# A second norm's root in two halves, later transposes, and other banks and halves for the last expert

**Trace summary.** How to read it: one execution, slowest core, us unless ns; L and a number is a source line. 1 busy time by engine, 2 the same in 40 slices (tenths; PEclk the granted TensorE clock), 3 DMA queues, 4 the chain that set the end, 5 groups by cost and what they waited for, 6 DMA issues and landing times.

```text
span 395.9 us, 5803 instructions; the slowest of 8 cores (394.2 to 395.9 us)
## 1 busy us (share of the span) xinstructions
PE 366.5 (93%) x1828; PEld 200.9 (51%) x1828; DVE 319.9 (81%) x501; ACT 155.4 (39%) x187; POOL 62.0 (16%) x48
## 2 busy tenths in 40 slices
PE   1397999999998999899999998999999999999995
PEld 0342444685787678782344743444454444444441
DVE  2767899959999999999977988988876666666566
ACT  2536625475340052642045466566722222222220
POOL 0110110000000133100024606754410000000000
PEclk9999999999999999999999999999999999999999
DMA  7996245100000001304904501531000200000002
GB/s 202 295 311 149 73 93 138 30 0 2 0 2 0 1 2 31 129 2 113 290 6 107 140 23 53 162 107 54 2 2 1 105 3 0 2 1 0 2 0 108
DMA packets 17097, 27.09 MB, mean 68 GB/s; under 512 B 3109, under 2 KB 8357, under 8 KB 16810
## 3 DMA queue, kind: packets, MB, share of 16 engines
q1 hardware_dynamic: 16130, 23.30, 19.6%
q0 software_dynamic: 640, 3.28, 3.9%
q10 hardware_dynamic: 296, 0.12, 0.1%
HBM read 22.96 MB, written 2.10 MB: 63 GB/s over the span
## 4 chain that ended last, share of the span: by engine, by line
PE 59%; DVE 23%; issue 9%; POOL 3%; ACT 3%; DMA 2%; DVEq 1%; SPq 0%; ACTq 0%; POOLq 0%
PE ps L390 16%; PE ps L391 16%; PE ps L392 16%; PE ps L556 5%; DVE xres L1341 2%; DVE prod L1065 2%; DMA x_sb<-in_x 2%; DVE y_parts L1147 2%; PE ps L416 1%; POOL y L1412 1%; PE ps L570 1%; PE ps L440 1%; PE ps L466 1%; POOL rstd L1422 1%; ACT up L712 1%
## 5 line engine op out<-in xcount | busy, mean ns | idle before, releaser
L1341 DVE SCALAR_TENSOR_TENSOR xres<-ps,pick,xres 128x512 f32<-128x512 f32 x128 | 86.8, 741 | 0.3 <-DVE rstd L901 0.3
L466 PE MATMUL ps<-z,fwd 128*128 128x256 f32 x256 | 56.8, 381 | 2.1 <-DVE prod L1069 1.4
L846 ACT ACTIVATE relu<-ps,b 128x512 f32<-128x512 f32 x32 | 22.0, 687 | 91.9 <-PE ps L392 91.9
L1327 DVE TENSOR_TENSOR hid_lo<-relu,hid_hi 128x512 f16<-128x512 f32 x32 | 26.2, 820 | 38.7 <-ACT hid_hi L849 38.7
L466 PEld LDWEIGHTS ps<-z,fwd 128*128 128x128 f32 x256 | 48.1, 190 | 10.4 <-issue 4.0
L390 PE MATMUL ps<-ht_hi,w_hi 128*128 128x512 f16 (+1 forms) x136 | 49.8, 366 | 0.1
L391 PE MATMUL ps<-ht_lo,w_hi 128*128 128x512 f16 (+1 forms) x136 | 49.8, 366 | 0.0
L392 PE MATMUL ps<-ht_hi,w_lo 128*128 128x512 f16 (+1 forms) x136 | 49.8, 366 | 0.0
L390 PE MATMUL ps<-w_hi,hid_hi 128*128 128x512 f16 x128 | 48.5, 379 | 0.8 <-DVE xres L1341 0.6
L392 PE MATMUL ps<-w_hi,hid_lo 128*128 128x512 f16 x128 | 48.5, 379 | 0.0
L391 PE MATMUL ps<-w_lo,hid_hi 128*128 128x512 f16 x128 | 48.5, 379 | 0.0
(11 more groups left out here) (181 smaller groups left out, 554.0 us busy)
## 6 DMA issues: line engine op xcount, KB each, us to landing
wst<-in_w1t SPq DMA_DIRECT2D x8, 512.0 KB, 4.3
wst<-in_w2t SPq DMA_DIRECT2D x8, 512.0 KB, 4.0
x_sb<-in_x SPq DMA_DIRECT2D x8, 256.0 KB, 7.5
inw_f<-in_in_w SPq DMA_DIRECT2D x2, 1024.0 KB, 11.3
decay<-in_decay SPq DMA_DIRECT2D x4, 512.0 KB, 13.0
xres<-in_x SPq DMA_DIRECT2D x8, 256.0 KB, 8.2
out<-xres SPq DMA_DIRECT2D x8, 256.0 KB, 2.4
inw_f<-in_in_w SPq DMA_DIRECT2D x2, 512.0 KB, 8.8
```

The source lines that it names most:

```text
L466: last = mm(o, fwd[:, at, :], z[Z_OF[kind, h]][:, pos, src, :], start=src == 0, stop=src == 1)
L846: fn(relu[n % 2][:, :], bank(B_HID[n % 3]), ACT.Relu, bias=b1[:, n % NE:n % NE + 1]).then_inc(h_r, 1)
L1327: tt(hid_lo[n % NHB][:, :], relu[n % 2][:, :], hid_hi[n % NHB][:, :], ALU.subtract).then_inc(h_l, 1)
L1341: stt(x1, bank(B_ACC + t), pick[m][:, t * NE + e:t * NE + e + 1], x1, ALU.mult, ALU.add).then_inc(o_d, 1)
```

**Timings so far.**

- time, median of 3 runs: 418.02 us (396.96 to 449.07)
- the three runs: 396.96, 449.07, 418.02 us
- profiled execution, span of the slowest core: 395.9 us (no own time is listed for it; the nearest of the runs is 396.96 us)
- spans of the 8 cores: 394.2 to 395.9 us
- PE busy: 366.5 us (93%)
- DVE busy: 319.9 us (81%)
- ACT, POOL busy: 155.4 us (39%), 62.0 us (16%)
- chain that ended last: PE 59%, DVE 23%, issue 9%, POOL 3%, ACT 3%, DMA 2%

**Computes.**

```python
x = x + hyena(layernorm(x), ...)           # ends in y @ out_w + out_b
xf = layernorm(x)                          # the "second norm"
prob = softmax(xf @ router_w.T + router_b)
mask = top 4 of the 16 blocks of each token
h = relu(where(mask, xf @ w1_block.T + b1_block, 0))
x = x + sum over blocks of where(mask, h, 0) @ w2_block.T + b2
```

**Patch.** The root for the first chunk is taken for tiles 0 and 1, then for tiles 2 and 3, with the residual and statistics of tile 2 between the power's issue and its use and those of tile 3 behind the first two normalisations. POOL takes its splits of weight pieces 1 and 2 behind the two powers. The transposes of the second chunk move from experts 3, 5, 7, 9 to 4, 6, 8, 10. The output of the last block goes to banks 0 to 3 instead of 4 to 7. In that block tile 3's product, add and store are done in two halves of 256 columns, the second in bank 4.

```diff
--- before.py
+++ after.py
@@ -297,7 +297,7 @@
                 eng.wait_ge(pt_d, NHALF * NPAIR)
 
 
-        PLAN = dict(norm=2, transpose=3)
+        PLAN = dict(norm=2, transpose=4)
         ROUTE_AT, TOP_AT = 11, 11
         NB, AHEAD = NCH * NE, 2
         EARLY_W = 3
@@ -305,6 +305,16 @@
 
         B_RO, B_XT, B_HID, B_ACC = (7, 2), 2, (0, 1, 3), 4
         OP_BANK, FIRST_XT = (0, 1, 6, 7, 4, 5, 2, 3), (0, 1, 6, 7)
+
+        def out_bank(n, t, part):
+
+            if n < NB - 1:
+                return bank(B_ACC + t)
+            return bank(B_ACC if part else t)
+
+        def out_parts(n, t):
+
+            return [slice(0, D // 2), slice(D // 2, D)] if (n, t) == (NB - 1, NTT - 1) else [slice(0, D)]
 
         def xn_h(m, t):
             return xn2[t if m == 0 else t % 2]
@@ -377,9 +387,10 @@
                 load_piece(i)
             for n in range(NT):
                 m, t = divmod(n, NTT)
-                sp.wait_ge(o_d, (m * NE + NE - 1) * NTT + t + 1)
-                sp.dma_start(out[n * P:(n + 1) * P, :], xres[:, n, :]).then_inc(o_st, 16)
-            sp.wait_ge(o_st, 16 * NT)
+                for i, cs in enumerate(out_parts(m * NE + NE - 1, t)):
+                    sp.wait_ge(o_d, (m * NE + NE - 1) * NTT + t + 1 + i)
+                    sp.dma_start(out[n * P:(n + 1) * P, cs], xres[:, n, cs]).then_inc(o_st, 16)
+            sp.wait_ge(o_st, 16 * (NT + 1))
 
         @block.tensor
         def _(pe):
@@ -612,9 +623,12 @@
                     if n == 0 and B_ACC + t == B_RO[0]:
                         pe.wait_ge(ro_ev, 1)
                     ts = slice(t * P, (t + 1) * P)
-                    wait(pe, o_d, (n - 1) * NTT + t + 1 if n else 0)
-                    mm3(bank(B_ACC + t), (hid_hi[i][:, ts], hid_lo[i][:, ts]), (w2_hi[:, e, :], w2_lo[:, e, :]),
-                        True, True).then_inc(f2, 1)
+                    wait(pe, o_d, (n - 1) * NTT + t + 1 if 0 < n < NB - 1 else 0)
+                    for part, cs in enumerate(out_parts(n, t)):
+                        if part:
+                            pe.wait_ge(o_d, (n - 1) * NTT + 1)
+                        mm3(out_bank(n, t, part)[:, cs], (hid_hi[i][:, ts], hid_lo[i][:, ts]), (w2_hi[:, e, cs], w2_lo[:, e, cs]),
+                            True, True).then_inc(f2, 1)
 
             pe.wait_ge(pt_d, 2 * NPAIR)
             pe.wait_ge(ob_l, 1)
@@ -1333,20 +1347,30 @@
                     dve.wait_ge(pk_d, m + 1)
                 for t in range(NTT):
                     x1 = xres[:, m * NTT + t, :]
-                    dve.wait_ge(f2, n * NTT + t + 1)
                     if e == 0:
                         dve.wait_ge(xr_b2, m * NTT + t + 1)
                     else:
                         dve.wait_ge(o_d, (n - 1) * NTT + t + 1)
-                    stt(x1, bank(B_ACC + t), pick[m][:, t * NE + e:t * NE + e + 1], x1, ALU.mult, ALU.add).then_inc(o_d, 1)
-
-
-            for t in range(NTT):
+                    for i, cs in enumerate(out_parts(n, t)):
+                        dve.wait_ge(f2, n * NTT + t + 1 + i)
+                        stt(x1[:, cs], out_bank(n, t, i)[:, cs], pick[m][:, t * NE + e:t * NE + e + 1], x1[:, cs], ALU.mult, ALU.add) \
+                            .then_inc(o_d, 1)
+
+
+            def residual_stats(t):
                 residual(0, t, OP_BANK[t])
                 stats_h(t)
-            aggregate(slice(0, NTT), st2_t, mv2, st2, ag2)
-            inverse_root(slice(0, NTT), mv2, rs2_t, nw2, ag2, rs2, 0)
-            for t in range(NTT):
+
+            for t in range(2):
+                residual_stats(t)
+            aggregate(slice(0, 2), st2_t, mv2, st2, ag2)
+            inverse_root(slice(0, 2), mv2, rs2_t, nw2, ag2, rs2, 0, lambda: residual_stats(2))
+            for t in range(2):
+                norm_h(0, t)
+            residual_stats(3)
+            aggregate(slice(2, NTT), st2_t, mv2, st2, ag2)
+            inverse_root(slice(2, NTT), mv2, rs2_t, nw2, ag2, rs2, 1)
+            for t in range(2, NTT):
                 norm_h(0, t)
             dve.wait_ge(rw_h, 1)
             stt(rw_lo[:, :, :].rearrange("p k n -> p (k n)"), rw_f[:, :, :].rearrange("p k n -> p (k n)"), SW,
@@ -1375,7 +1399,7 @@
                         stats_h(NTT + 2 * n + k)
                 if n == 1:
                     aggregate(slice(NTT, NT), st2_t, mv2, st2, ag2)
-                    inverse_root(slice(NTT, NT), mv2, rs2_t, nw2, ag2, rs2, 1, lambda: low_hidden(AHEAD + 2))
+                    inverse_root(slice(NTT, NT), mv2, rs2_t, nw2, ag2, rs2, 2, lambda: low_hidden(AHEAD + 2))
                 if m + 1 < NCH:
                     t = tile_at("norm", e)
                     if t is not None:
@@ -1425,7 +1449,7 @@
                 power(slice(HALF * turn, HALF * (turn + 1)), tables["rstd"], tables["newton"], rs_d, turn)
 
             def power_h(turn):
-                tiles = (slice(0, NTT), slice(NTT, NT))[turn]
+                tiles = (slice(0, 2), slice(2, NTT), slice(NTT, NT))[turn]
                 power(tiles, tables["rstd2"], tables["newton2"], rs2, turn)
 
             g_.memset(minus_half[:, :], -0.5).then_inc(half_set, 1)
@@ -1444,16 +1468,17 @@
                 pool.wait_ge(xn_2, n + 1)
                 tt(xres[:, n, :], xres[:, n, :], b2[:, :], ALU.add).then_inc(xr_b2, 1)
 
-            for i in range(2):
+            split_w(0)
+            power_h(0)
+            power_h(1)
+            pool.wait_ge(xn_2, NTT)
+            for i in range(1, 3):
                 split_w(i)
-            power_h(0)
-            pool.wait_ge(xn_2, NTT)
-            split_w(2)
             pool.wait_ge(b2_in, 16)
             for n in range(NTT):
                 add_b2(n)
-            power_h(1)
-            pool.wait_ge(rs2, 8)
+            power_h(2)
+            pool.wait_ge(rs2, 12)
             pool.wait_ge(w_l, READY_W)
             for e in range(NE):
                 if READY_W + e < NW:
```

**Outcome.** The kernel now needs 1.0% more time.

The changed kernel is slower by 1.0%: the ratio of its times to those of before is 1.0102, 95% interval 1.0066 to 1.0138.

What follows compares the result with a forecast made beforehand. PE, busy 93% of the span, was taken to set the pace where the change acts, waiting for DVE; DVE ends last. +1.3 -1.3 -0.2 = -0.2 us from 396.96 gave 396.8 us, range 394.5 to 419.0.

Steps and rivals of the forecast that it cites:

- a later first expert: Before the experts: DVE pays the root's latency twice, its low parts end 1.3 us later, so the first expert starts later: +1.3 us.
- a wait taken out of the expert loop: Expert loop: the second half's transposes, moved one expert (5.2 us) later, no longer wait 1.3 us: -1.3 us.
- -0.2 us at the end: Tail: halves cost DVE some 0.1 us and shorten the last store by perhaps 0.3 us.
- The 0.99 us wait of PE before the first transposes goes: First norm: tiles 0 and 1 are normalised while PE still runs the projection, so the transposes' 0.99 us delay goes.
- its weight split as a slower case: POOL's second weight piece split later frees staging some 10 us later; PE waits for weights: 406.0 us; over 2% slower: 0.05.
- Other banks let PE run ahead, which DVE can't use: Tail: DVE ends last, its twelve adds running without a gap to 392.79 us, while PE's last matmul ends at 391.11.

**Why the prediction was wrong.**

The prediction was "no difference": +1.3 us for a later first expert, -1.3 us for a wait taken out of the expert loop, -0.2 us at the end. Measured were +2.65 us in the body (from the second norm's first residual add on DVE to the last block's relu) and about +0.9 us in the tail behind it, together 3.5 us on a typical core, a ratio of 1.0102 (1.0066 to 1.0138).

**The main cause is the split of the root.** Done alone it added 2.4 us of the 2.65 (2.4 to 2.8 by core). It puts two delays on DVE. The root of tiles 2 and 3 ends later on DVE, so the first expert's first relu comes 1.14 us later and DVE reaches its share of the weight parts 1.17 us later; and POOL, whose split of a weight piece was moved behind both powers, still runs its four bias adds when DVE computes its first two low hidden parts, which take 3.43 us instead of 1.28. DVE's router work thus starts 2.95 us later on core 1, which is the sum of these: +1.17, +2.15, and -0.37 for two weight parts that ran shorter (4.10 against 4.47 us). An idle stretch of 0.63 us on DVE took up part of it: DVE's adds of the third expert come 2.39 us later, PE waits 1.2 us for them at the fourth expert, and the delay stays to the end. With the bias adds cut to one column and DVE's low parts put first, the split root in place, 2.44 us came back and the body was 0.24 us from before's. Those bias adds also slowed the two weight parts ahead (2.55 us without them), so that run gives DVE more than the collision took, and no run took out the collision alone (with one of POOL's weight splits put between its two powers it went, but that split delayed DVE by 1.44 us in another place, and the body was 180.4 us on the one core without a stretch at half clock). An estimate can be worked out from the relus. From the first to the seventh PE needs 27.07 us where DVE doesn't hold it up at the fourth expert (17.36 to 44.43 us after the first residual add with the later transposes alone, 17.32 to 44.39 with the bias adds cut), and 28.3 us in the changed kernel (18.51 to 46.82). So the later start alone would cost about 1.15 of the 2.37 us, and DVE's backlog at the fourth expert the other 1.2.

- *The 0.99 us wait of PE before the first transposes goes.* Half right: 0.5 us came back, before the third tile's transposes.
- *DVE pays the root's latency twice, so the first expert starts 1.3 us later.* Right in kind and nearly in size: the first relu came 1.14 us later on six cores.
- *That costs 1.3 us of the total.* This step failed. With DVE's low parts put ahead of its residual adds the first expert started as early as before, and the total up to the last relu stayed at 180.2 us. The start of the first expert was one path, DVE's backlog at the fourth expert another, and the second one set the time. I followed DVE to the first matmul and POOL not at all beyond a remark on its weight split as a slower case, where I priced late weights, at 406.0 us and without a sum, and not DVE's slowdown. Late weights are not the cause: PE's one wait for POOL's weight part, 0.7 us, is there with the transposes' move alone.
- *One expert later, the 1.3 us wait in the loop goes.* This step failed too. The wait went and 0.70 and 0.73 us came at the next weight part and the next adds: with the move alone the kernel took 0.28 us more, not 1.3 less. The wait named the tile that came last; behind it stood the whole of DVE, late by its own queue, and PE met it again at two places 3.5 us apart.
- *Other banks let PE run ahead, which DVE can't use.* Right: DVE's adds still run without a gap (8.11 us for thirteen, before 7.99 for twelve).
- *The halves cost DVE 0.1 us and shorten the last store: -0.2 us.* The cost is right (0.12 us). The gain did not show: the tail was 12.7 us on one core, 0.6 less than before, and 14.2 to 14.4 on seven, 0.9 more. With one whole store the tail was 14.1 to 14.5 as well, so the store's halves are not the reason. The tails of 14.0 us and more have a 16 KB packet of instructions about 10 us after the last relu, among the last stores; those of 13.6 us and less have it by 8.4 us. The cause is argued from that match, not tested. Where neither this packet nor an 8 KB one lay among the stores the tail was 12.7 to 12.9 us with the halves and 12.7 to 13.3 us without, so a gain of the halves isn't shown either.

The three parts add up: +2.37 for the root (on its three cores without a stretch at half clock) and +0.28 for the transposes make the 2.65 of the body, and the tail's edits alone gave about +0.7 in the tail. The range reached to 419.0 us because of the spread of before's times and not by a step of the sum; the median of seven, 419.18 us, fell 0.2 us above it, and says nothing on the steps.

**What to carry to other kernels.**

When work is put off on an engine that sits off the critical path, list what the bottleneck's neighbour does beside its new place, with the durations of the same instruction alone and beside it: here two low parts took 3.43 us instead of 1.28 beside POOL's adds that nobody waited for. A wait that ends with one tile is only worth its length if the engine named is early for the next things it owes; else the wait moves (1.30 us became 0.70 and 0.73). Find the latest path at the next meeting point before pricing a delay: taking 1.14 us out of the earlier one gave nothing.

**What the runs showed of the hardware.**

**DVE and POOL exclude each other for whole instructions.** A DVE step of 0.14 us took 1.58 and ended within 0.03 us of POOL's 2.1 us instruction; a low hidden part of 0.69 us took 2.61 beside POOL's weight splits in the loop, in the kernel before too. DVE's residual adds, which read PSUM, kept their 0.67 to 0.69 us.

**PE's clock fell after the longer wait, on some cores.** In the changed kernel's profiled execution two of eight cores had a stretch of 3.4 us at a granted clock of 0.50, the lower of the two levels (1.2 GHz), behind PE's waits of 0.5 and 1.8 us with little work between. The windows of cores 2 and 1 of the changed kernel (stretch, busy us of PE, its weight loads, DVE, ACT, POOL, then granted clock, DMA share, GB/s):

```profile
216.00:218.00 2.00, 0.40 (x4) 0.16 (x2) 2.00 (x5) 1.08 (x2) 2.00 (x2) 1.00 0.01 4
218.00:220.00 2.00, 1.82 (x11) 1.43 (x12) 2.00 (x5) 0.00 (x0) 2.00 (x2) 0.66 0.42 140
220.00:222.00 2.00, 2.00 (x11) 1.39 (x10) 2.00 (x2) 0.00 (x0) 2.00 (x2) 0.50 0.77 257
```
```profile
216.00:218.00 2.00, 0.79 (x8) 0.54 (x5) 2.00 (x5) 1.43 (x3) 1.90 (x1) 1.00 0.02 4
218.00:220.00 2.00, 1.44 (x14) 1.32 (x15) 2.00 (x4) 0.00 (x0) 2.00 (x2) 1.00 0.30 60
220.00:222.00 2.00, 2.00 (x21) 1.80 (x19) 2.00 (x3) 0.00 (x0) 2.00 (x3) 1.00 0.78 231
```

Core 2 gets through 11 matmuls where core 1 gets through 21. With the root's split alone it was five cores of eight. It cost 1.65 us at the first relu but only 0.4 us at the last: PE caught up with DVE, which was the later one. With POOL's split moved between the powers PE waited 1.9 and 1.8 us, and it was five of the six cores read, one for 3.41 us and four for 6.83. There PE didn't wait for DVE at the fourth expert, and the cost reached the last relu in full: 181.8 us on the one and 182.8 to 183.3 on the four, beside 180.4 on the core without. With DVE's low parts first, PE waited 0.6 us there and no core fell.
